# Causal masks on VectorE and undivided value products in two streamed attentions of a four-layer decoder

## What was changed

The mask products are gone. Where a causal piece holds the diagonal, VectorE runs one instruction that adds a 512-wide mask (taken from its end, so that it fits the piece's width) and takes the maximum; it writes a bf16 copy of the masked scores that nothing reads. The value products of a step run undivided, 512 columns at once, between the pieces of the two head pairs, in both attentions; the order of a step on TensorE is scores of pair 0, pieces of pair 1, value products, turn and projections, pieces of pair 0, scores of pair 1. The turn and projections move from the end of the step to that place on VectorE and ScalarE too.

```diff
-            pool.affine_select(out=env.causal_qk[:, :], in_=env.causal_qk[:, :], compare_op=ALU.is_ge, fill=MASKED,
-                               base=0, pattern=[[-1, P]], channel_multiplier=1).then_inc(s.shaped, 1)
+            pool.affine_select(out=env.causal_wide[:, :], in_=env.causal_wide[:, :], compare_op=ALU.is_ge, fill=MASKED,
+                               base=CH - P, pattern=[[-1, CH]], channel_multiplier=1).then_inc(s.shaped, 1)
...
-                    for side in range(2 if chunk and masked else 0):
-                        to = spot(("piece", c, 2 * (1 - p) + side))
-                        pe.matmul(to[:, k1 - k0 - P:k1 - k0], env.identb[:, :], env.causal_qk[:, :], start=False, stop=True,
-                                  skip_group_check=True).then_inc(s.dve_filled, 1)
...
-                def weigh(step, later):
+                def weigh(step):
...
-                    n = hi - lo
-                    mid = n // 2 if n == CH else n
-                    c0, c1 = (mid, n) if later else (0, mid)
...
+                    for a in range(HU):
+                        mm = pe.matmul(acc[32 * a:32 * (a + 1), lo - half * CH:hi - half * CH],
+                                       v[:, g // 2 % 2, j, units[g][1] % 2 * HU + a, :], prob[:, step % PROBS, a, 0:hi - lo],
+                                       start=opens[i], stop=closes[i], skip_group_check=True)
+                    mm.then_inc(s.av_done, 1)
...
                 for step in range(NS):
-                    c = step + LEAD if step + LEAD < NC else None
-                    group(step, 0, c)
-                    if step >= LAG:
-                        weigh(step - LAG, False)
-                    group(step, 1, c)
-                    if step >= LAG:
-                        weigh(step - LAG, True)
-                    if c is not None:
+                    c = step + LEAD
+                    scores(step, 0)
+                    if c < NC:
+                        pieces(c, 1)
+                    if step >= LAG:
+                        weigh(step - LAG)
+                    if c < NC:
                         extras(c)
+                        pieces(c, 0)
+                    scores(step, 1)
...
-                        dve.tensor_reduce(cmax[:, a, t:t + 1, k0 // CH], spot(key)[:, 0:k1 - k0], AX.X, ALU.max)\
-                           .then_inc(s.dve_freed, 1)
+                        if kind == "causal" and k1 == (t + 1) * P:
+                            dve.tensor_tensor_reduce(out=masked[:, a, 0:k1 - k0], in0=spot(key)[:, 0:k1 - k0], in1=env.causal_wide[:, CH - (k1 - k0):],
+                                                     scale=1.0, scalar=-3e38, op0=ALU.add, op1=ALU.max,
+                                                     accum_out=cmax[:, a, t:t + 1, k0 // CH]).then_inc(s.dve_freed, 1)
+                        else:
+                            dve.tensor_reduce(cmax[:, a, t:t + 1, k0 // CH], spot(key)[:, 0:k1 - k0], AX.X, ALU.max)\
+                               .then_inc(s.dve_freed, 1)
```

More of the change, by code:

```diff
@@ L102, in _ @@
         def _(pool):
-            tiles = (env.ident, env.identb, env.causal_qk, env.causal_kq, env.window_qk, env.window_kq)
+            tiles = (env.ident, env.identb, env.causal_wide, env.causal_kq, env.window_qk, env.window_kq)
             for t in tiles:
@@ L1171, in turns_due @@
     def turns_due(c):
-        spots = [c - 1] * (c > 0) + [c] * (c == NC - 1)
-        return [i // nC * HALVES + chunk_half[i % nC] for i in spots
-                if i % nC == nC - 1 or chunk_half[i % nC] != chunk_half[i % nC + 1]]
+        i = c - 1
+        ends = c and (i % nC == nC - 1 or chunk_half[i % nC] != chunk_half[i % nC + 1])
+        return [i // nC * HALVES + chunk_half[i % nC]] if ends else []
     entries, holders, taken = {}, [], [0, 0]
@@ L1187, in stacked_attention @@
     for c in range(NC):
-        for a in (2, 3, 0, 1):
+        for a in (2, 3):
             enter(("piece", c, a), 1)
@@ L1193, in stacked_attention @@
             enter(item, int(item[0] == "values" and biased))
+        for a in (0, 1):
+            enter(("piece", c, a), 1)
+    enter(("turn", N * HALVES - 1), 1)
     def masked_sides(step):
@@ L1215, in stacked_attention @@
             cmax = sbuf(nc, inner, "cmax", [P, HU, TL, NP])
+            masked = sbuf(nc, inner, "masked", [P, HU, CH], BF16) if kind == "causal" else None
             negc = sbuf(nc, inner, "negc", [P, 2, HU, TH])
@@ L1374, in project_values, with scores @@
                     mm.then_inc(s.dve_filled if biased else s.act_filled, 1)
[L1376 to L1394, removed]
+                def scores(step, p):
+                    g = step // nS
+                    if step:
+                        pe.wait_ge(s.exp_done, 2 * (step - 1) + p + 1)
+                    if p == 0 and opens[step % nS]:
+                        pe.wait_ge(c_loaded[half_of[step % nS]], 32 * (g + 1))
+                    j, lo, hi, _ = steps[step % nS][0]
+                    for side in range(2):
                         rows = slice(64 * side, 64 * (side + 1))
@@ L1397, in group, with pieces @@
                                        start=True, stop=True, skip_group_check=True)
[L1398 to L1401, removed]
+                    mm.then_inc(s.s_ready, 1)
+                def pieces(c, pair):
+                    gm = c // nC
+                    if pair == 1 and c in (0, TH):
+                        front.await_copies(pe, c // TH)
+                    elif pair == 1 and c % nC == 0:
+                        pe.wait_ge(*stacks_done(gm))
+                    t, k0, k1, _ = chunks[c % nC][0]
+                    for side in range(2):
+                        key = ("piece", c, 2 * pair + side)
@@ L1402, in group @@
                         room(key)
                         rows = slice(64 * side, 64 * side + HP)
[L1404 to L1407, removed]
-                    for side in range(2 if chunk and masked else 0):
-                        to = spot(("piece", c, 2 * (1 - p) + side))
-                        pe.matmul(to[:, k1 - k0 - P:k1 - k0], env.identb[:, :], env.causal_qk[:, :], start=False, stop=True,
-                                  skip_group_check=True).then_inc(s.dve_filled, 1)
+                        pe.matmul(spot(key)[:, 0:k1 - k0], stack_of(0, gm)[rows, pair, t * P:(t + 1) * P],
+                                  stack_of(1, gm)[rows, pair, k0:k1], start=True, stop=True, skip_group_check=True).then_inc(s.dve_filled, 1)
@@ L1413, in extras, with turn @@
+                def turn(n):
+                    key = ("turn", n)
+                    room(key)
+                    pe.wait_ge(s.neg_ready, n + 1)
+                    pe.transpose(spot(key)[0:HU * TH, 0:P], negc[:, n % 2].rearrange("p a t -> p (a t)"), env.ident[:, :])\
+                      .then_inc(s.dve_filled, 1)
                 def extras(c):
                     for n in turns_due(c):
-                        key = ("turn", n)
-                        room(key)
-                        pe.wait_ge(s.neg_ready, n + 1)
@@ L1418, in extras @@
-                        pe.transpose(spot(key)[0:HU * TH, 0:P], negc[:, n % 2].rearrange("p a t -> p (a t)"), env.ident[:, :])\
-                          .then_inc(s.dve_filled, 1)
+                        turn(n)
                     for what, g, x in projections_due(c):
@@ L1430, in weigh @@
                     j, lo, hi, _ = steps[i][0]
-                    n = hi - lo
-                    mid = n // 2 if n == CH else n
-                    c0, c1 = (mid, n) if later else (0, mid)
[L1434 to L1439, removed]
+                    if masked_sides(step):
+                        pe.wait_ge(s.cleaned, cleaned_by[step + 1])
+                    else:
+                        pe.wait_ge(s.exp_done, 2 * (step + 1))
+                    if opens[i]:
                         pe.wait_ge(*freed_of(("values", g // 2, 3 if kind == "full" or half else 1)))
@@ L1453, in _ @@
                 for c in range(LEAD):
-                    for p in range(2):
-                        group(None, p, c)
+                    pieces(c, 1)
                     extras(c)
+                    pieces(c, 0)
                 pe.wait_ge(s.ones_ready, 2)
                 for step in range(NS):
-                    c = step + LEAD if step + LEAD < NC else None
-                    group(step, 0, c)
+                    c = step + LEAD
+                    scores(step, 0)
+                    if c < NC:
+                        pieces(c, 1)
                     if step >= LAG:
-                        weigh(step - LAG, False)
-                    group(step, 1, c)
-                    if step >= LAG:
-                        weigh(step - LAG, True)
-                    if c is not None:
+                        weigh(step - LAG)
+                    if c < NC:
                         extras(c)
+                        pieces(c, 0)
+                    scores(step, 1)
```

(35 more changed lines are left out.)

## The computation

```python
def _L1_attn_ref(x, Wq, bq, Wk, bk, Wv, bv, Wo, bo):
    q, k, v = ...                      # split_heads(x @ W + b): 16 heads of 16
    scores = jnp.einsum('bhqd,bhkd->bhqk', q, k) / math.sqrt(hd)
    causal = jnp.tril(jnp.ones((s, s), dtype=bool))
    scores = jnp.where(causal[None, None], scores, jnp.asarray(-10000.0, scores.dtype))
    probs = jax.nn.softmax(scores, axis=-1)
    ctx = jnp.einsum('bhqk,bhkd->bhqd', probs, v)
    return ctx.transpose(0, 2, 1, 3).reshape(b, s, d) @ Wo + bo

def _L2_attn_ref(x, Wq, Wk, Wv, W_out, b_out):
    ...                                # the same without a mask, without q, k, v biases
```

## The kernel as it stood

| what | value |
|---|---|
| profiled execution: its own time, its span | 2658.48 us, 2656.8 us |
| TensorE products busy, whole span | 2344.6 us (88%) |
| VectorE busy, whole span | 1434.5 us (54%) |
| ScalarE busy, whole span | 1136.6 us (43%) |
| L1534, VectorE maxima of pieces | 896, 514.7 us, 625 ns each |
| of these 128x384, 360 to 620 us | 52, 549 ns each |
| L1519, ScalarE exponentials | 448, 413.6 us |
| L1444, value products (two instructions each) | 3200, 268.4 us |
| L1410, mask products | 256, median 229 ns |

### One profiled run, no edit

One profiled execution on the slowest core, in us unless ns is written; L12 is line 12 of the kernel. 1 busy time (PEld: TensorE's weight loads), 2 busy tenths in 40 slices (PEclk: granted clock), 3 DMA queues, 4 the chain that ended last, 5 costly groups with the idle time before them and its releaser, 6 DMA issues. The chain is left out here.

```text
span 2656.8 us, 42598 instructions
## 1 busy us (share of the span) xinstructions
PE 2344.6 (88%) x15672; PEld 1547.6 (58%) x15672; DVE 1434.5 (54%) x3277; ACT 1136.6 (43%) x1948; POOL 652.7 (25%) x852
## 2 busy tenths in 40 slices
PE   1489998999899999959999998889899799599996
PEld 1377754444436799934444434267665545489995
DVE  6825375785565222257888883666568456511114
ACT  6543334655433111135667665342343334234444
POOL 6110232222110033231101000200156410245551
PEclk8689977998998999978999999779999799699998
DMA  5200122220112199832112101022111110588896
GB/s 190 63 4 1 32 52 35 49 49 17 29 34 106 42 333 334 307 106 40 26 25 43 31 2 49 2 66 72 33 26 27 45 28 2 181 294 347 354 346 236
DMA packets 86594, 269.52 MB, mean 101 GB/s; under 512 B 25306, under 2 KB 44242, under 8 KB 70124
## 3 DMA queue, kind: packets, MB, share of 16 engines
q1 hardware_dynamic: 70708, 233.69, 28.3%
q0 software_dynamic: 15680, 33.12, 3.9%
HBM read 207.95 MB, written 23.94 MB: 87 GB/s over the span
## 5 line engine op out<-in xcount | busy, mean ns | idle before, releaser
L1534 DVE TENSOR_REDUCE cmax<-ring 128x1 f32<-128x512 f32 (+3 forms) x896 | 514.7, 625 | 141.6 <-PE ring L1404 78.5
L1519 ACT ACTIVATE prob<-st_ps 128x1024 f32<-128x1024 f32 x448 | 413.6, 932 | 243.6 <-PE st_ps L1396 241.0
L2980 PE MATMUL A<-xbT,w 128*128 128x128 f32 x2512 | 301.5, 276 | 0.3 <-issue 0.3
L2980 PEld LDWEIGHTS A<-xbT,w 128*128 128x128 f32 x2512 | 291.6, 193 | 0.6 <-issue 0.5
L1444 PE MATMUL acc<-prob,v 128*32 128x256 f32 (+2 forms) x3200 | 268.4, 410 | 1.2 <-POOL prob L1337 0.7
L3220 DVE COPY yb<-C 128x256 f32<-128x256 f32 x118 | 50.0, 424 | 284.1 <-PE C L2988 284.1
L2897 POOL DMA_INDIRECT y_rows_dram<-yb,dst x118 | 116.4, 986 | 323.8 <-DVE yb L3220 320.6
L2988 PE MATMUL C<-w,hid 128*128 128x256 f32 x632 | 149.5, 380 | 0.0
L1396 PE MATMUL st_ps<-qst,kst 64*128 64x512 f32 (+3 forms) x560 | 139.9, 497 | 9.1 <-DMA qst<-crow 7.8
L1404 PE MATMUL ring<-kst,qst 48*128 48x512 f32 (+3 forms) x560 | 131.1, 404 | 9.9 <-DVE cmax L1534 6.6
L2884 POOL DMA_INDIRECT xb<-x_rows_dram,src x118 | 115.0, 975 | 99.4 <-DVE src L3190 64.1
(11 more groups left out here) (462 smaller groups left out, 4501.6 us busy)
## 6 DMA issues: line engine op xcount, KB each, us to landing
w<-L3f_W_dram SPq DMA_DIRECT2D x79, 1026.0 KB, 8.4
w<-L1f_W_dram SPq DMA_DIRECT2D x39, 1536.0 KB, 8.9
room<-y_rows_dram SPq DMA_DIRECT2D x8, 1024.0 KB, 9.2
kst<-parts SPq DMA_DIRECT2D x120, 64.0 KB, 2.4
qst<-parts SPq DMA_DIRECT2D x120, 64.0 KB, 2.4
gate<-L2f_gates_dram SPq DMA_DIRECT2D x5, 1536.0 KB, 7.1
first<-parts SPq DMA_DIRECT2D x96, 64.0 KB, 2.4
qT<-dense SPq DMA_DIRECT2D x84, 64.0 KB, 2.4
```

The lines of the kernel that those rows point to most:

```text
L1519: act.activation(prob[:, step % PROBS, 2 * p:2 * p + 2, 0:n], st_ps[:, p, :, 0:n], ACT.Exp, scale=scale)\
L1534: dve.tensor_reduce(cmax[:, a, t:t + 1, k0 // CH], spot(key)[:, 0:k1 - k0], AX.X, ALU.max)\
L2980: mm = pe.matmul(A[:, j % 2 * 2 + a, f * TB:(f + 1) * TB], up_w(w[:, j % WB], a, k, f), xbT[:, j % 2, k, :], start=(k == 0), stop=(k == KT ...
```

## Measured

Faster: a run takes 0.97% less time than it did.

The changed kernel takes 2632.57 us (median of 4 runs, 2630.68 to 2634.49) against 2654.89 us (4 runs, 2652.93 to 2661.32): a ratio of 0.9903, 95% interval 0.9887 to 0.9919, or some 22 us. The profiled execution took 2631.3 us, its span is 2629.6 us.

The account below looks back on a forecast made before the run. TensorE was taken to set the pace of both attention stages, VectorE a close second in the full one. Gains of 20 us (causal) and 8 us (full), together about 28 us, gave 2627 us, 8 times in 10 between 2604 and 2660 us.

Parts of the forecast that it names:

- mask products gone: Causal stage: 128 pairs of mask products at 0.22 us leave TensorE, 28 us; with value products 35 us, 20 us after waits.
- the 7 us from the value products: Causal stage: undivided value products save 0.15 us in each of 48 steps, 7 us.
- The fused pass on VectorE: Causal stage, VectorE: mask add and maximum in one pass cost no more than the plain maximum, 549 ns at 384 columns.
- The way to slower, a pass at half rate: Causal stage: fused pass at half rate, VectorE needs 279 us, kernel ends near 2675 us; chance of slower overall 0.14.
- value products that take 0.99 us undivided: Full attention: 0.99 instead of 1.14 us in each of 128 steps, 19 us, of which VectorE leaves perhaps 8 us.
- the longer gap between the two pairs of score products fits the ring of three PSUM banks: Order of a step: the longer gap fits the ring, as VectorE needs over 1 us for a pair.

## Looking back

### Why the prediction was right in its sum and wrong in one of its reasons

The forecast was 2627 us; 2632.57 us came, 22 us below the kernel before, and the ratio is 0.9903 (0.9887 to 0.9919). The main cause is that the mask products left TensorE: with the mask on VectorE and everything else as before, the kernel took 2643.1 us against 2657.6 us, 14.5 us less (ratio 0.9948, 0.9926 to 0.997). The other 8 us or so are the net of a gain in the full attention, where TensorE's clock no longer fell, and a smaller loss in the causal stage.

- **Causal stage, mask products gone.** The forecast counted 128 pairs of mask products of 0.22 us each, 28 us of TensorE, and 7 us from undivided value products, and left 20 us of this after new waits. The stage ended 16.9 us earlier in the profiles. With the mask moved to VectorE alone it ended 22.4 us earlier, in an execution 12 us below that kernel's median; at the full clock a unit of four heads went from 31.66 to 29.15 us, or from 36.68 to 33.78 us where it also makes projections. So this reason was right, and the 7 us from the value products did not come.
- **The fused pass on VectorE** was taken to cost what a plain maximum costs. It does: 553 against 549 ns at 384 columns, 687 against 684 ns at 512. Its separate read of the accumulator, 83 ns, overlaps the next pass. The way to slower, a pass at half rate, did not come.
- **Full attention, 11.8 us less in the profiles.** The forecast allowed 8 us, from value products that take 0.99 us undivided instead of 1.14 us in halves, 0.15 us in each of 128 steps. The 0.99 us was right, and the gain did not come from it, so that the size came out near is luck. The step that failed is the sentence that the longer gap between the two pairs of score products fits the ring of three PSUM banks, through which TensorE hands scores to VectorE for their maxima. (The four heads of a unit go in two pairs, 0 and 1.) It does not fit: the second piece (a score product for the maxima) of pair 1 waits for a bank, the long value products stand behind it in TensorE's order, and a plain step went from 2.51 to 2.70 us. With undivided products alone it went to 2.94 us. When the maxima in the changed kernel were taken over half the columns, so that VectorE freed banks sooner, the plain step fell to 2.43 us: the ring sets it.
- **What gave the gain there instead** is TensorE's clock. Before, TensorE stood still for 1.00 us nine times in the steady part, while VectorE transposed finished sums, and six of these waits were followed by a fall of the granted clock to half. The four units with falls took 2.5 to 4.3 us longer than in the changed kernel, 13.6 us in all; the units without a fall took no longer, 52.83 against 52.79 us for instance. Units of the old order that happened to have no fall took 45.34 and 45.74 us, where they took 48.32 and 48.61 us with falls. In the changed kernel TensorE waits at most 0.64 us at a time until the last pieces, and its clock stays at 1.00 from 1223 to 1560 us; the units took 45.01 and 45.04 us. At the full clock the two orders are within 0.7 us a unit, the last unit apart: the longer plain steps are paid for by shorter ones where VectorE transposes, 3.25 instead of 3.98 us. How much the clock gives differs between executions: the kernel with the mask moved alone has the old full attention, and it took 427.4 us there, 6.5 us more than the change and not 11.8.
- **Which part does it.** The new place of the turn (the transpose of the maxima) and of the projections alone left the waits and the falls and took 2668.0 us (ratio 1.0037, 1.0014 to 1.0059). The whole change with halved products, and the scores of pair 1 back in their old place, took 2650.4 us (ratio 0.9977, 0.995 to 1.0003); in its profile, of an execution 11 us above the median, the full attention was back at 432.6 us. Undivided products alone kept the clock up in the full attention, but their step was too long; that kernel took 2675.1 us (ratio 1.0058, 1.0034 to 1.0082), and more of its loss lay in the causal stage, which ended 13.2 us later with some 34 us at the half clock. Moving the scores of pair 1 behind the pieces of pair 0 takes 0.24 us out of the loop, 2.94 to 2.70 us; no run made that move alone, the 0.24 us is read from the two timelines.
- **The causal stage paid a little for this.** Its units with projections took 33.78 us with the mask alone and 35.53 us with the whole change.

That falls cost the time is shown, by units of the same code with and without them. That the 1.00 us waits bring them on in the full attention is likely and not shown outright. In the four kernels with halved value products and full maxima, with 46 such waits in the steady part, all 21 falls came within 2 us of the end of one; where the waits were 0.75 us or less, there was none. But 25 waits were not followed by a fall, and in the causal stage three falls came with no wait over 0.4 us in the 5 us before them (two in the change with halved products, one with undivided products alone). What sets off a fall stays open.

### What to carry to other kernels

Work taken from the busiest engine shortens a step only if no loop through a small ring of buffers is as long: add up one round of it (fill, read, refill, and whatever stands behind the refill in the engine's order) before counting the gain. Look at the granted clock in short stretches before explaining a stage: two orders that are equally fast at full clock differed by 6.5 to 12 us, because the clock fell in one of them and not in the other. Where the clock falls by chance, a single profile can lie 12 us from the median; compare stretches at the full clock. Test the parts of a change both alone and together: here two parts were each slower alone, the mask alone gave 14.5 us, and the whole, with a new order of the scores that no run made alone, gave 22 us.

### What the runs showed of the hardware

In the full attention before, a wait of TensorE of 1.00 us amid dense work was followed by the half clock in six of nine cases, for some 3.5 us up to about 10 us, although TensorE was busy without a break meanwhile. The fused add and maximum with an accumulator, PSUM scores against a bf16 mask, started one pass every 0.61 us at 512 columns, as plain maxima do (0.62 us). How often the clock fell differed between executions: the full attention of two kernels that are identical there took 432.7 and 427.4 us, and ten executions of one kernel took from 2638.96 us at a mean granted clock of 0.916 to 2675.43 us at 0.897.
